# Attention: the next sequence's rows normalised in 13 parts within the first pair, q/k weights asked for two pairs ahead, accumulator awaited where it is used

## The edit

The layernorm of the next sequence is cut into 13 parts and moved from the start of a sequence's last pair into groups 8 to 20 of its first pair; the rows are asked for at the start of that pair. The q/k weights of pair r+2 are asked for in pair r, as soon as the buffer of pair r is free, and two more sets stand behind the eight in DRAM, so that the index runs on into the next sequence. VectorE waits for the accumulator only ahead of the first output piece that adds to it.

```diff
+ROWS_FROM = 8
+def starts_rows(b, r):
+    return isinstance(r, int) and r == 0 and not (isinstance(b, int) and b == BATCH - 1)
 ...
-    if fresh:
-        steps.append(("norm_x", 0, 1))
 ...
+            if rows and i >= ROWS_FROM:
+                steps.append(("norm_x", i - ROWS_FROM, 1))
 ...
+                            sp.dma_start(dram["qk"][PAIRS:, :, i, part, kt, :].rearrange("r p c -> p r c"),
+                                         cols[:, :2 * P].rearrange("p (r c) -> p r c", c=P)).then_inc(sem(f"kept{order}"), 16)
 ...
             def start():
                 load_x(0)
-                load_qk(0, 0, 0)
+                load_qk(0, 0)
                 load_v(0)
+                load_qk(1, 1)
                 load_acc(0)
 ...
             def pair(b, r, par, before, after, fresh, twin):
                 g = b * PAIRS + r
+                if isinstance(r, int) and r == 0 and not (isinstance(b, int) and b == BATCH - 1):
+                    sp.wait_ge(sem("xn"), b * QT + QT)
+                    load_x(b + 1)
                 if after:
-                    if not (isinstance(g, int) and g == 0):
-                        sp.wait_ge(sem("k_done"), g * 2)
-                    load_qk(g + 1, 0 if fresh else r + 1, 1 - par)
+                    sp.wait_ge(sem("k_done"), g * 2 + 2)
+                    load_qk(r + 2, par)
                     place(g + 1, 1 - par)
 ...
-                if isinstance(r, int) and r == 0:
-                    if not isinstance(b, int) or b < BATCH - 1:
-                        load_x(b + 1)
-                    if before:
-                        store_acc(b - 1, b)
-                        sp.wait_ge(sem("stored"), b * 16)
-                        load_acc(b)
+                if isinstance(r, int) and r == 0 and before:
+                    store_acc(b - 1, b)
+                    sp.wait_ge(sem("stored"), b * 16)
+                    load_acc(b)
 ...
-            def norm_x(n):
-                dve.wait_ge(sem("x_loaded"), n * 16)
-                for j in range(QT):
-                    nc.vector.bn_stats(stats[:, j, :], x[:, j, :]).then_inc(sem("stats"), 1)
 ...
+            def norm_x(n, step):
+                if step < QT:
+                    if step == 0:
+                        dve.wait_ge(sem("x_loaded"), n * 16)
+                    nc.vector.bn_stats(stats[:, step, :], x[:, step, :]).then_inc(sem("stats"), 1)
+                elif step == QT:
+                    dve.wait_ge(sem("stats"), n * QT)
+                    dve.sem_inc(sem("passed"), 1)
+                    for j in range(QT):
+                        nc.vector.bn_aggr(moments[:, j, :], stats[:, j, :]).then_inc(sem("moments"), 1)
+                    dve.wait_ge(sem("moments"), n * QT)
+                    nc.vector.tensor_scalar(var_eps[:], moments[:, :, 1], LN_EPS, None, ALU.add).then_inc(sem("var_eps"), 1)
+                elif step <= QT + QT // 2:
+                    if step == QT + 1:
+                        dve.wait_ge(sem("rstd"), n)
+                    for j in range(2 * (step - QT - 1), 2 * (step - QT)):
+                        nc.vector.tensor_scalar(xn[:, j, :], x[:, j, :], moments[:, j, 0:1], rstd[:, j:j + 1],
+                                                ALU.subtract, ALU.mult).then_inc(sem("xn"), 1)
 ...
             def pair(b, r, par, before, after, fresh, twin):
                 g = b * PAIRS + r
-                if before:
-                    dve.wait_ge(sem("acc_loaded"), b * 16 + (0 if isinstance(r, int) and r == 0 else 16))
 ...
                     elif kind.endswith("_lo"):
+                        if kind == "wo_lo" and i == 0:
+                            dve.wait_ge(sem("acc_loaded"), b * 16 + (0 if isinstance(r, int) and r == 0 else 16))
                         piece(kind[:-3], i, g + 1, g - 1)
```

More of the change, by code:

```diff
@@ L609, in score_chunks, with pair_steps @@
     return [(CHUNK - first, 0, first), (CHUNK, first, w - first)]
-def pair_steps(before, after, fresh, values):
+def starts_rows(b, r):
+    return isinstance(r, int) and r == 0 and not (isinstance(b, int) and b == BATCH - 1)
+def pair_steps(before, after, fresh, values, rows=False):
     q, k, v, turn_o, wo, turn_x = ([(kind, c, dg) for c in range(n)] for kind, n, dg in (
@@ L724, in store @@
                         if i < 2:
-                            sp.dma_start(dram["qk"][:, :, i, part, kt, :].rearrange("r p c -> p r c"),
+                            sp.dma_start(dram["qk"][0:PAIRS, :, i, part, kt, :].rearrange("r p c -> p r c"),
                                          cols.rearrange("p (r c) -> p r c", c=P)).then_inc(sem(f"kept{order}"), 16)
+                            sp.dma_start(dram["qk"][PAIRS:, :, i, part, kt, :].rearrange("r p c -> p r c"),
+                                         cols[:, :2 * P].rearrange("p (r c) -> p r c", c=P)).then_inc(sem(f"kept{order}"), 16)
                         else:
@@ L736, in stored @@
     def stored(sp):
-        for order, count in enumerate((128, 64, 64, 32)):
+        for order, count in enumerate((128, 128, 128, 32)):
             sp.wait_ge(sem(f"kept{order}"), count)
@@ L746, in on_pool @@
             if order >= 2:
-                pool.wait_ge(sem(f"kept{order - 2}"), 128 if order == 2 else 64)
+                pool.wait_ge(sem(f"kept{order - 2}"), 128)
             hi, lo = parts[order % 2]
@@ L759, in on_scalar @@
             if order >= 2:
-                act.wait_ge(sem(f"kept{order - 2}"), 128 if order == 2 else 64)
+                act.wait_ge(sem(f"kept{order - 2}"), 128)
             nc.scalar.activation(parts[order % 2][0][:], raw[i][:], ACT.Copy).then_inc(sem("hi"), 1)
@@ L887, in _, with load_qk @@
         def _(sp):
-            def load_qk(g, r, par):
+            def load_qk(r, par):
                 sp.dma_start(w_qk[par][:].rearrange("p w s k c -> p (w s k c)").bitcast(F32),
@@ L952, in end @@
                 sp.wait_ge(sem("stored"), BATCH * 16)
+                sp.wait_ge(sem("w_qk0"), 16 * (BATCH * PAIRS // 2 + 1))
             over_pairs(sp, start, pair, end)
@@ L1016, in pair @@
                 g = b * PAIRS + r
-                if fresh:
-                    root(b + 2)
                 if after and par == 1:
@@ L1024, in pair @@
                     values(g + 1, 0 if fresh else r + 1, 1 - par)
+                if starts_rows(b, r):
+                    root(b + 2)
             pool.sem_inc(sem("o_sum"), AHEAD["o_sum"])
@@ L1157, in pair @@
                 prev = ("k_lo", 2 * g + 2)
-                for kind, i, dg in pair_steps(before, after, fresh, par == 1):
+                for kind, i, dg in pair_steps(before, after, fresh, par == 1, starts_rows(b, r)):
                     if kind == "scores":
@@ L1305, in normalise @@
                     nc.vector.reciprocal(rden[:], den[:]).then_inc(sem("rden"), 1)
-            def norm_x(n):
-                dve.wait_ge(sem("x_loaded"), n * 16)
-                for j in range(QT):
-                    nc.vector.bn_stats(stats[:, j, :], x[:, j, :]).then_inc(sem("stats"), 1)
[L1312 to L1321, removed]
+            def norm_x(n, step):
[16 more added lines that the diff above has]
+                                                ALU.subtract, ALU.mult).then_inc(sem("xn"), 1)
             def start():
-                norm_x(1)
+                for step in range(QT + QT // 2 + 1):
+                    norm_x(1, step)
                 for n, (kind, c) in enumerate(START_PIECES):
@@ L1331, in pair @@
                 g = b * PAIRS + r
-                if before:
-                    dve.wait_ge(sem("acc_loaded"), b * 16 + (0 if isinstance(r, int) and r == 0 else 16))
-                for kind, i, dg in pair_steps(before, after, fresh, par == 1):
+                for kind, i, dg in pair_steps(before, after, fresh, par == 1, starts_rows(b, r)):
                     if kind == "norm_x":
-                        norm_x(b + 2)
+                        norm_x(b + 2, i)
                     elif kind == "max":
@@ L1365, in macaron @@
     }
-    dram["qk"] = nc.dram_tensor("w_qk_split", (PAIRS, P, 2, 2, KT, P), F32, kind="Internal").ap()
+    dram["qk"] = nc.dram_tensor("w_qk_split", (PAIRS + 2, P, 2, 2, KT, P), F32, kind="Internal").ap()
     dram["wv"] = nc.dram_tensor("w_v_split", (TWINS + 1, P, 2, KT, 2 * P), F32, kind="Internal").ap()
```

## What the kernel has to compute

```python
def attention(query, Wq, Wk, Wv, Wo, span_val):      # per sequence, 16 heads of 64
    q, k, v = (split_heads(query @ W) for W in (Wq, Wk, Wv))
    w = einsum('bhqd,bhkd->bhqk', q, k) / 64 + causal
    w = softmax(w)
    mask = clip((arange(s) + span_val * s) / 33, 0, 1)
    w = w * mask
    w = w / (sum(w, -1) + 1e-8)
    return einsum('bhqk,bhkd->bhqd', w, v).reshape(b, s, 1024) @ Wo

x = x + 0.5 * ffn(layernorm(x))
x = x + attention(layernorm(x), ...)
x = x + 0.5 * ffn(layernorm(x))
```

## The kernel as it stood

| | us |
|---|---|
| median of 3 runs (4048.67 to 4053.14) | 4051.02 |
| the profiled execution | 4053.32 |
| its span | 4051.3 |
| PE busy | 3636.0 (90%) |
| DVE busy | 3089.6 (76%) |
| ACT busy | 2380.1 (59%) |
| POOL busy | 824.1 (20%) |

### One profiled run, no edit

How to read it: one execution, slowest core, us unless ns; L and a number is a source line. 1 busy time by engine, 2 the same in 40 slices (tenths; PEclk the granted TensorE clock), 3 DMA queues, 4 the chain that set the end, 5 groups by cost and what they waited for, 6 DMA issues and landing times. The chain is left out here.

```text
span 4051.3 us, 90034 instructions
## 1 busy us (share of the span) xinstructions
PE 3636.0 (90%) x29924; PEld 3264.7 (81%) x29924; DVE 3089.6 (76%) x4884; ACT 2380.1 (59%) x5622; POOL 824.1 (20%) x830
## 2 busy tenths in 40 slices
PE   0899996998999899889989988998998899599998
PEld 0899995887788788778878877887787788489998
DVE  7999984777677677767766776776677677599997
ACT  1444443776676577667766766676676667344444
POOL 2222321211121111112111111121121112122222
PEclk9999998999999999999999999999999999799999
DMA  6111104443443444344444434343443434211111
GB/s 208 42 55 47 57 32 128 109 97 84 124 118 84 116 104 103 84 116 110 101 101 108 112 84 116 94 117 90 110 109 88 113 91 115 86 35 55 47 52 34
DMA packets 160295, 372.54 MB, mean 92 GB/s; under 512 B 19552, under 2 KB 59360, under 8 KB 159456
## 3 DMA queue, kind: packets, MB, share of 16 engines
q1 hardware_dynamic: 159968, 368.73, 35.2%
HBM read 128.79 MB, written 38.54 MB: 41 GB/s over the span
## 5 line engine op out<-in xcount | busy, mean ns | idle before, releaser
L1213 ACT ACTIVATE at_eT_hi<-at_t_ps 128x512 f16<-128x512 f32 (+3 forms) x1536 | 753.9, 493 | 582.9 <-PE at_t_ps L1125 542.4
L1294 DVE SCALAR_TENSOR_TENSOR at_eT_lo<-at_t_ps,at_eT_hi 128x512 f16<-128x512 f32 (+3 forms) x1536 | 830.7, 553 | 241.7 <-ACT at_eT_hi L1213 158.5
L1205 ACT ACTIVATE at_e_rows<-at_s_ps,at_neg_max 128x1024 f32<-128x1024 f32 (+7 forms) x1024 | 767.6, 750 | 109.1 <-DVE at_neg_max L1288 108.7
L1288 DVE TENSOR_REDUCE at_neg_max<-at_s_ps 128x1 f32<-128x1024 f32 (+7 forms) x1024 | 767.8, 750 | 49.2 <-PE at_s_ps L1115 39.9
L1125 PE MATMUL at_t_ps<-at_ident,at_e_rows 128*128 128x128 f32 x4608 | 779.7, 279 | 21.7 <-DVE at_eT_lo L1294 18.3
L1139 PE MATMUL at_o_ps<-at_v_cols,at_eT_hi 128*128 128x130 f16 x4608 | 694.2, 221 | 16.7 <-ACT at_o_raw L1221 15.0
L1139 PE MATMUL at_o_ps<-at_v_cols,at_eT_lo 128*128 128x130 f16 x4608 | 693.9, 220 | 0.0
L1111 PE MATMUL at_s_ps<-at_kh_st,at_q_st 128*128 128x512 f32 (+2 forms) x1536 | 587.7, 383 | 49.8 <-issue 25.1
L1125 PEld LDWEIGHTS at_t_ps<-at_ident,at_e_rows 128*128 128x128 f32 x4608 | 511.4, 143 | 58.1 <-DVE at_eT_lo L1294 33.7
L1112 PE MATMUL at_s_ps<-at_kl_st,at_q_st 128*128 128x512 f32 (+2 forms) x1536 | 520.1, 346 | 0.0
L1139 PEld LDWEIGHTS at_o_ps<-at_v_cols,at_eT_hi 128*128 128x128 f16 x4608 | 449.6, 98 | 31.8 <-ACT at_o_raw L1221 18.0
(11 more groups left out here) (184 smaller groups left out, 7491.0 us busy)
## 6 DMA issues: line engine op xcount, KB each, us to landing
at_kh_st<-at_k_hi SPq DMA_DIRECT2D x256, 256.0 KB, 4.4
at_kl_st<-at_k_lo SPq DMA_DIRECT2D x256, 256.0 KB, 5.8
at_w_qk<-w_qk_split SPq DMA_DIRECT2D x64, 512.0 KB, 6.1
at_q_st<-at_q_hi SPq DMA_DIRECT2D x128, 256.0 KB, 3.9
at_q_st<-at_q_lo SPq DMA_DIRECT2D x128, 256.0 KB, 4.9
at_w_v<-w_v_split SPq DMA_DIRECT2D x66, 256.0 KB, 5.7
at_w_out<-w_out_split SPq DMA_DIRECT2D x64, 256.0 KB, 5.7
ffn_x_rows<-in_L_attn_query_dram SPq DMA_DIRECT2D x32, 256.0 KB, 2.8
```

The lines of the kernel that those rows point to most:

```text
L1205: nc.scalar.activation(e_rows[:, n % 4, :w], s_ps[n % 2][:, col:col + w], ACT.Exp, bias=neg_max[:, n % 4:n % 4 + 1], accum_out=e_sum[:, pa ...
L1213: nc.scalar.activation(eT[0][:, i % EBUF, :count * P], t_ps[i % 2][:, :count * P], ACT.Copy, scale=PSCALE).then_inc(sem("eT_hi"), 1)
L1288: nc.vector.tensor_reduce(neg_max[:, n % 4:n % 4 + 1], s_ps[n % 2][:, col:col + P * (j + 1)], AX.X, ALU.max, negate=True).then_inc(sem("ma ...
L1294: nc.vector.scalar_tensor_tensor(out=eT[1][:, i % EBUF, :count * P], in0=t_ps[i % 2][:, :count * P], scalar=PSCALE, in1=eT[0][:, i % EBUF, ...
```

## Timing with the edit

Faster: a run takes 2.3% less time than it did.

| | before | after |
|---|---|---|
| median, us | 4051.99 | 3959.67 |
| lowest to highest, us | 4048.67 to 4053.14 | 3957.30 to 3962.08 |
| span of the profiled execution, us | 4051.3 | 3958.5 |
| PE busy | 3636.0 (90%) | 3601.4 (91%) |
| DVE busy | 3089.6 (76%) | 3084.1 (78%) |

The ratio is 0.9773, with a 95% interval of 0.9757 to 0.9790: 92.3 us faster.

The account below looks back on a forecast made before the run. TensorE was taken to bound the attention stage. Removing two stops gives 122 us, less 28 for VectorE, 14 for lost catching up and 2 for stores: net 78 to 86, taken as 84; predicted 3967 us, 3935 to 4000.

Parts of the forecast that it names:

- The first stop, the normalisation ahead of the last pair: Opening of a sequence's last pair: TensorE's wait for normalised rows and the slow clock behind it go, seven times 7.9, 55 us.
- The second stop, at the second pair: Opening of the second pair: overlapping waits for q/k weights and accumulator end, with the slow clock behind; seven times 9.5, 67 us.
- VectorE gets 8 us more in 30 us of which it is busy for 23.89: First pair: the moved normalisation makes 32 us in 30, holding TensorE up 4 us per sequence, 28 in all.
- After a stop TensorE catches up: Behind each stop: TensorE caught up with full buffers; losing that costs about 1 us per stop, 14 us.
- The extra weight stores: Storing the extra q/k weights costs perhaps 2 us.
- The way to slower, a clock of 0.50 through the first pairs: First pairs: parts break TensorE's run, clock 0.50 holds for 25 us of work; 231 us against 122, 4160 us; slower 0.03.
- TensorE stops twice per sequence: At the openings of a sequence's last and second pairs; each stop costs its wait, then time at a lower granted clock.

## Looking back

### Why the prediction was right, and in which step it was not

The kernel became 92.3 us faster (4051.99 to 3959.67 us). **The main cause is that two of TensorE's stops per sequence are gone, the one for the next sequence's normalised rows and the one for the q/k weights and the accumulator: they cost 53 and 65 us over the stage, wait and slow clock together, and the moved work on VectorE takes 26 us of it back.** The prediction was 3967 us in a range of 3935 to 4000. Its terms, 122 - 28 - 14 - 2, add up to 78 us; it took 84, for which it gave no reason. Lengths of pairs below run from the start of a pair's third exponential on ScalarE to that of the next pair.

- *The first stop, the normalisation ahead of the last pair: 7.9 us in each of seven sequences, 55 in all (5.6 us of waiting, 2.3 us of half clock).* Right. With the normalisation moved alone the kernel took 4028.10 us against 4051.55; its pairs 7 and 8, where the stop had been, became 54.4 us shorter in sum. In the full change they gave 47.3 + 5.6 = 52.9 us. One case in the middle of the stage gives 6.8 us ahead of the last pair's third exponential and 1.1 to 1.3 behind it, 8 us; the first sequence's gives 6.9.
- *The second stop, at the second pair: 9.5 us in each of seven, 67 in all, and the two waits in it overlap, so that only 7 us of waiting count.* Right. In the last sequence, whose first pair has no parts, the stop's removal alone is seen: 47.9 to 39.0 us, and 0.4 us in the next pair, 9.4 us, of which 7.0 were the wait itself. The weights came late for the reason that was given: in the kernel before, SyncE asked for them right behind the accumulator's reload, which waits for its store (SyncE's timeline there; start, us to issue, transfer):

```profile
3191.93 0.40 SPq L922 DMA_DIRECT2D rows<-at_acc  x1
3197.02 0.38 SPq L917 DMA_DIRECT2D at_acc<-rows  x1
3197.80 0.35 SPq L889 DMA_DIRECT2D at_w_qk<-w_qk_split  x1
```

  Over the stage the stop was worth 36.4 + 2.3 (the gain of pairs 1 and 2) + 26 (what the parts cost there) = 65 us. The prediction said that each wait is ended by its own edit; the runs show more, that it takes both. With the weights asked for ahead alone the kernel was 15.4 us faster, since TensorE then stopped 5.1 us for VectorE, which was waiting for the accumulator. With the accumulator awaited later alone it took 4053.56 us against 4051.55, no gain at all, since TensorE still stopped 7 us for the weights.
- *VectorE gets 8 us more in 30 us of which it is busy for 23.89, which makes 32 in 30, so it holds TensorE up by about 4 us per first pair, 28 in all.* Right in that it holds TensorE up, and in the size. The 8 us are too many, as they add up instructions that overlap: in the kernel before, eight statistics in a row took 2.72 us and eight subtractions 2.67, and with the small ones the work is 6.2 us, so 30.1 in 30. The 4 us were not worked out from anything, and that they fit is in part luck: the same work in an earlier place cost 1.9 us, as the end of this item shows.

  With the parts left out the first pairs took 38.8 us and not 42.7, 26 us in all, though the rows were still loaded there. But the cost doesn't spread over the 13 parts. The 13 parts are eight statistics, one aggregate of them and four double subtractions. Laid over the last sequence's first pair from the third exponential on, a pair with parts is 0.2 us behind at the thirteenth exponential, where the eight statistics are done, 1.3 at the next, and 2.0, 3.5 and 3.7 at the ones behind. So the eight statistics cost about 0.2 us, and the aggregate and the four double parts the rest. They fall where the output sums (at_acc) stand too, and VectorE has no gap left there but the wait for GpSimd's root, the reciprocal square root of the variances (the timeline; start, us, and in brackets the idle time before):

```profile
2414.70 0.67 DVE L1304 SCALAR_TENSOR_TENSOR at_eT_lo<-at_t_ps,at_eT_hi 128x512 f16<-128x512 f32 x1
2415.29 0.68 DVE L1292 TENSOR_TENSOR at_acc<-at_side_ps,at_acc 128x512 f32<-128x512 f32 x1
2415.89 0.63 DVE L1327 BATCH_NORM_AGGREGATE at_moments<-at_stats 128x2 f32<-128x6 f32 x8
2416.55 0.17 DVE L1329 TENSOR_SCALAR at_var_eps<-at_moments 128x8 f32<-128x8 f32 x1
2416.66 0.42 DVE L1304 SCALAR_TENSOR_TENSOR at_eT_lo<-at_t_ps,at_eT_hi 128x256 f16<-128x256 f32 x1
2417.00 0.68 DVE L1298 TENSOR_REDUCE at_neg_max<-at_s_ps 128x1 f32<-128x512 f32 x1
2418.49 0.74 DVE L1334 TENSOR_SCALAR at_xn<-at_x,at_moments,at_rstd 128x256 f32<-128x256 f32 x2 [0.81 <-POOL at_rstd L983]
2419.14 0.42 DVE L1304 SCALAR_TENSOR_TENSOR at_eT_lo<-at_t_ps,at_eT_hi 128x256 f16<-128x256 f32 x1
2419.47 0.68 DVE L1292 TENSOR_TENSOR at_acc<-at_side_ps,at_acc 128x512 f32<-128x512 f32 x1
2420.07 0.81 DVE L1298 TENSOR_REDUCE at_neg_max<-at_s_ps 128x1 f32<-128x640 f32 x1
2420.80 0.73 DVE L1334 TENSOR_SCALAR at_xn<-at_x,at_moments,at_rstd 128x256 f32<-128x256 f32 x2
```

  TensorE stops for it (its timeline at the same place):

```profile
2419.61 0.55 PE L1135 MATMUL at_t_ps<-at_ident,at_e_rows 128*128 128x128 f32 x3 [1.06 <-DVE at_eT_lo L1304]
...
2422.18 0.66 PE L1135 MATMUL at_t_ps<-at_ident,at_e_rows 128*128 128x128 f32 x4 [0.60 <-DVE at_eT_lo L1304]
...
2423.89 0.50 PE L1099 MATMUL at_side_ps<-at_w_out,at_oT_hi 128*128 128x256 f32 x2 [0.83 <-DVE at_acc L1292]
```

  With the parts five groups earlier, and GpSimd's copies kept away from them, the first pair took 40.9 us, 1.9 more than without parts, and the kernel was 103.9 us below the one before. The last five parts then stand where VectorE has room: with the parts left out it was busy 7.39 of the 9 us of that place (2391 to 2400 us), and 7.22 of the 8 us behind it (2400 to 2408 us), where the change puts them. How much of the 1.8 us between the two places is this, and how much the wait of 0.81 us for the root, which went too, stays open.
- *After a stop TensorE catches up, so that losing the stop costs 1 us each, 14 in all.* This is the step that failed; no row stood behind it. In the last pairs of sequences 2 to 7, laid over each other from the third exponential on, the kernel before falls 1.1 to 1.3 us behind the one after at the fifth exponential, in the slow clock, and is still 1.1 to 1.3 us behind at the sixteenth and last: nothing is caught up. (By the next pair's third exponential the difference is still 0.7 to 1.3 us in five of the six. Behind the fourth sequence it is -0.3, as there another stop, told in the last item, took 1.4 us longer after the change, with the slow clock behind it, than at the neighbouring sequences' ends.) So the wait and the slow clock behind it are the whole price of a stop, 5.6 + 2.3 us predicted and 8 measured. Without this term the sum is 122 - 28 - 2 = 92 us, and 92.3 were measured. That it fits so closely is luck: the stops gave 118 us and not 122, the parts cost 26 and not 28, and the stores nothing.
- *The extra weight stores cost perhaps 2 us.* They don't show: the first exponential starts at 664.5 us, and at 665.6 us before.
- *The way to slower, a clock of 0.50 through the first pairs.* It did not come: the clock is 1.00 in the 30 us of a first pair in which TensorE was busy only 26.33.
- *TensorE stops twice per sequence.* It stops a third time, in both kernels, at the ends of sequences 2 to 6: 3.1 to 3.3 us of waiting each after the change, for nothing that the profile names, and behind it a granted clock down to 0.50. The last pairs that end so took 55.8 to 57.2 us, the others 51.9 and 51.8. This takes nothing from the forecast, as the change leaves it alone, but it is 20 us or more that remain. It falls where the kernel's loop over the sequences turns; that the turn is its cause is not shown, as no run took it out.

### What to carry to other kernels

A stop is worth its wait and the slow clock behind it, both read from windows around it; here the work behind it paid none of that back. Where two engines wait at the same place for two transfers of one queue, price the edits together: here asking for the weights earlier gave 15 us alone, awaiting the accumulator later nothing, and both together about 65. Work moved out of a stop into a running stretch is paid where the receiving engine has no gap, so put the largest pieces where its timeline shows idle time, and look at what other engines do there. Read the rows of waits that name no releaser too: a stop can hide in them.

### What the runs showed of the hardware

Two of VectorE's passes from x to xn (256 fp32 values per partition each) took 0.73 us together after the change. With the parts five groups earlier, two such pairs of passes took 1.72 and 1.62 us while GpSimd ran its subtraction of value halves (1.12 us), and ended 0.15 us and 0.47 us after it. In the same stretch VectorE's step out of PSUM took its usual 0.68 us beside GpSimd's cast. The Trainium skill, "SBUF — State Buffer", section "Who interferes with whom", says that VectorE and GpSimd share one pair of ports, which the first to issue holds for a whole instruction, and that a tensor_scalar can need it in a two-port mode. With GpSimd's copies held back the same passes took 0.73 us, the first pair fell from 42.8 to 40.9 us, and the kernel was 103.9 us below its kernel before in place of 90.7, so the traces agree that the two engines hold each other up. Which mode the passes ran in no run here shows.

Behind the stop for the normalised rows, in which TensorE had idled 5.6 us, it ran at 1.2 GHz, its lower level (granted clock 0.50 in a stretch of 5 us). Behind the stop for the weights, 7.0 us of idling, the mean of 5 us was 0.56, most of it at the lower level. After the change it ran at 2.4 GHz (1.00) in the same places. The stop of 3.3 us at the end of the fourth sequence was followed by 0.50 in a stretch of 4 us. The idle gaps of up to 1.1 us that the parts leave in the first pair did not bring the clock down.
